# Row maxima enter the score tiles by a float32r product with a selector instead of by a 97th contraction row

**Trace summary.** One profiled execution on the slowest core, in us unless ns is written; L12 is line 12 of the kernel. 1 busy time (PEld: TensorE's weight loads), 2 busy tenths in 40 slices (PEclk: granted clock), 3 DMA queues, 4 the chain that ended last, 5 costly groups with the idle time before them and its releaser, 6 DMA issues. The chain is left out here.

```text
span 1123.1 us, 14495 instructions
## 1 busy us (share of the span) xinstructions
PE 969.4 (86%) x3938; PEld 517.2 (46%) x3939; DVE 477.3 (42%) x1250; ACT 315.6 (28%) x596; POOL 377.0 (34%) x353
## 2 busy tenths in 40 slices
PE   4798998899989998999449999289888999999993
PEld 2344544454445444445238887243333444444441
DVE  4557555766667654566443322463652000000000
ACT  1133322323333322234133333123111232222321
POOL 1543334445533353445420000340352223232231
PEclk9898998999999998999769999689999999999997
DMA  7622354334423354443233342344475455555542
GB/s 290 151 50 70 73 104 85 71 69 83 83 62 58 70 126 88 106 108 107 70 103 122 113 139 112 85 122 140 152 272 186 101 92 88 98 83 96 90 78 38
DMA packets 50815, 118.94 MB, mean 106 GB/s; under 512 B 6161, under 2 KB 6161, under 8 KB 48977
## 3 DMA queue, kind: packets, MB, share of 16 engines
q1 hardware_dynamic: 28464, 64.10, 24.5%
q0 software_dynamic: 11216, 29.76, 12.4%
q10 hardware_dynamic: 11088, 24.52, 6.3%
HBM read 47.18 MB, written 50.07 MB: 87 GB/s over the span
## 5 line engine op out<-in xcount | busy, mean ns | idle before, releaser
L789 PE MATMUL scoresT<-QT,KT 97*128 97x128 f32 (+3 forms) x512 | 174.3, 449 | 23.2 <-DMA QT<-negs 23.2
L608 ACT ACTIVATE PT<-scoresT 128x512 f32<-128x512 f32 (+1 forms) x176 | 98.4, 559 | 186.8 <-PE scoresT L791 183.6
L1203 PE MATMUL c_H<-w,c_xT 128*128 x312 | 143.6, 603 | 2.0 <-issue 0.5
L465 DVE CUSTOM_DVE_ANT_0 maxima<-maxima,masked 128x128 f32<-128x128 f32 (+3 forms) x256 | 121.4, 506 | 53.3 <-PE maxima L766 51.9
L1258 DVE TENSOR_TENSOR c_a<-c_H,c_sil 128x256 f32<-128x256 f32 x51 | 21.6, 424 | 225.7 <-ACT c_sil L1239 225.7
L789 PEld LDWEIGHTS scoresT<-QT,KT 97*128 97x128 f32 x512 | 87.1, 194 | 64.0 <-issue 29.8
L1203 PE MATMUL c_Y<-w,c_aT 128*128 (+1 forms) x204 | 96.2, 594 | 1.8 <-ACT c_aT L1245 0.9
L766 PE MATMUL maxima<-KT,QT 96*128 96x128 f32 (+3 forms) x256 | 89.8, 404 | 2.4 <-DVE negmax L465 2.0
L1203 PEld LDWEIGHTS c_H<-w,c_xT 128*128 128x128 f32 x312 | 56.1, 189 | 65.1 <-issue 64.8
L278 POOL TENSOR_TENSOR rot<-rot 128x512 f32<-128x512 f32 x16 | 20.3, 1271 | 183.9 <-DVE rot L446 183.9
L1629 POOL DMA_INDIRECT out<-c_y,tokens_cur x39 | 61.3, 1573 | 39.1 <-POOL tokens_cur L1625 32.6
(11 more groups left out here) (229 smaller groups left out, 1559.0 us busy)
## 6 DMA issues: line engine op xcount, KB each, us to landing
xn<-xs_c SPq DMA_DIRECT2D x39, 288.0 KB, 3.6
xs_c<-pad ACTq DMA_DIRECT2D x36, 288.0 KB, 7.0
QT<-rot SPq DMA_DIRECT2D x32, 256.0 KB, 5.0
w<-in_w SPq DMA_DIRECT2D x8, 1024.0 KB, 5.0
xn<-xs_b SPq DMA_DIRECT2D x19, 256.0 KB, 2.7
ys_b<-xn ACTq DMA_DIRECT2D x19, 256.0 KB, 2.1
xs_b<-pad ACTq DMA_DIRECT2D x18, 256.0 KB, 7.2
w<-in_w SPq DMA_DIRECT2D x9, 512.0 KB, 3.6
```

Source lines behind the costliest of these rows:

```text
L465: last = v.tensor_tensor_reduce(out=part, in0=part, in1=masked[:, SEQ - w:], scale=1.0, scalar=LOWEST, op0=ALU.add, op1=ALU.max, accum_out ...
L608: a.activation(PT[j][:, heads[0]:heads[-1] + 1, :], ST[i % 2][:, 0:len(heads) * w].rearrange("p (h q) -> p h q", q=w), ACT.Exp).then_inc(s ...
L789: te.matmul(ps[:, x * w:(x + 1) * w], KT[0:QROW + 1, slot, j * P:(j + 1) * P], QT[0:QROW + 1, slot, j * P:], start=(x == 0), stop=False)
L1203: last = self.nc.tensor.matmul(out, l, r, start=(c == 0 and n == 0), stop=(c == chunks - 1 and n == len(terms) - 1))
```

**Starting point.**

| what | before |
|---|---|
| time, median of 3 runs (lowest to highest) | 1118.45 us (1114.6 to 1118.49) |
| the profiled execution: its own time, its span | 1124.84 us, 1123.1 us |
| TensorE busy, 60 to 560 us (sum of its stretches) | 450 of 500 us |
| float32 score products (L789), 2 records for each | x512, mean 449 ns |
| float32r maxima products (L766), 1 record for each | x256, mean 404 ns |
| copy `negs` by ScalarE (L596), 4x512 | x16, median 588 ns |
| one DMA of `negs` into the slots, 400 to 420 us: issued, first score product that waits for it | 405.22, 410.93 us |
| VectorE memset of the row of ones (L495), 3.88 us after the start | 3.47 us |

**Task.**

```python
qf = concat([q_nope, q_pe])          # 32 + 64 = 96 per head
kf = concat([k_nope, k_pe])
scores = einsum('bnhd,bmhd->bhnm', qf, kf) * scale
scores = where(mask, scores, finfo.min)          # causal
probs  = softmax(scores)                          # subtracts the row's maximum
out    = einsum('bhnm,bmhd->bnhd', probs, vf)
x = x + out.reshape(b, n, h * V_DIM) @ Wo
```

**Change tried.** The maxima are no longer copied into the slots. The query and key slots have 96 rows in use, and each score product is followed by a second product into the same tile: a selector of 4 x 128, whose row h is ones for head h and whose other rows are zeros, against the four rows of `negs`. Both are float32r. GpSimd builds the selector at the start; the memset of the row of ones, the 16 DMAs and their semaphore are gone. The first score product now waits for ScalarE's copy, and ScalarE overwrites `negs` when the scores of the group before are complete.

```diff
-        negs = sb("negs", [GROUP, SEQ])
+        negs = sb("negs", [GROUP, SEQ], F32R)
+        select = sb("select", [GROUP, GROUP, P], F32R)
...
+        one_row = later[0:GROUP, :, 0:P]
...
-            def maxima(m):
-                sp.wait_ge(s_ts, pj.count["NEG", m])
-                first = (m % 2) * GROUP
-                sp.dma_start(QT[QROW:QROW + 1, first:first + GROUP, :], negs[:, :].unsqueeze(1)).then_inc(s_nr, 16)
...
-            maxima(0)
...
-                if n + 1 < GROUPS:
-                    maxima(n + 1)
...
+            g.memset(one_row, 0.0).then_inc(s_row, 1)
+            pool.wait_ge(s_row, 1)
+            g.affine_select(out=one_row, in_=one_row, compare_op=ALU.not_equal, fill=1.0, base=0,
+                            pattern=[[-1, GROUP], [0, P]], channel_multiplier=1).then_inc(s_row, 1)
+            pool.wait_ge(s_row, 2)
+            g.tensor_copy(select[:, :, :], one_row).then_inc(s_row, 1)
...
-            v.memset(KT[QROW:QROW + 1, :, :], 1.0).then_inc(s_row, 1)
...
             def maxima(m):
                 ps = tile("NEG", m)
                 if m > 0:
-                    act.wait_ge(s_nr, NEG_DONE * m)
+                    act.wait_ge(s_st, NF * m)
                 a.activation(negs[:, :], ps[0:GROUP, :], ACT.Copy, scale=-1.0).then_inc(s_ts, 1)
...
                 if f == 0:
-                    pe.wait_ge(s_nr, NEG_DONE * (n + 1))
+                    pe.wait_ge(s_ts, pj.count["NEG", n])
...
-                    te.matmul(ps[:, x * w:(x + 1) * w], KT[0:QROW + 1, slot, j * P:(j + 1) * P], QT[0:QROW + 1, slot, j * P:],
+                    te.matmul(ps[:, x * w:(x + 1) * w], KT[0:QK, slot, j * P:(j + 1) * P], QT[0:QK, slot, j * P:],
                               start=(x == 0), stop=False)
+                    te.matmul(ps[:, x * w:(x + 1) * w], select[:, h, :], negs[:, j * P:], start=False, stop=False)
...
-            pe.wait_ge(s_row, 1)
+            pe.wait_ge(s_row, 3)
```

More of the change, by code:

```diff
@@ L50 @@
 GROUPS = BATCH * NG
-QROW = QK
 FILLS_S = ([(0, (h,)) for h in range(GROUP)] + [(1, (h,)) for h in range(GROUP)] + [(2, (0, 1)), (2, (2, 3)), (3, (0, 1, 2, 3))])
@@ L179, in attention_block @@
         s_wo, s_wh, s_wl = sem("wo_loaded"), sem("wo_high_ready"), sem("wo_low_ready")
-        s_cst, s_row = sem("constants_ready"), sem("ones_row_ready")
+        s_cst, s_row = sem("constants_ready"), sem("selector_ready")
         s_pad = sem("pad_ready")
@@ L189, in attention_block @@
         s_qk, s_kp = [sem(f"qk_in_slots{p}") for p in range(2)], [sem(f"kpe_in_slots{p}") for p in range(2)]
-        s_nr = sem("negmax_in_slots")
         s_x = [s_x0] + [sem(f"x_loaded{b}") for b in range(1, BATCH)]
@@ L202, in attention_block @@
         QK_DONE = 16 * 4
-        NEG_DONE = 16
         @block.sync
```

**After the run.** The edit cost 9.2% of the run time.

The kernel takes 1222.01 us (median of 4 runs, 1215.35 to 1240.26) where it took 1118.13 us in the same comparison: 1.0917 times as long, with a 95% interval of 1.0862 to 1.0972. One of the four runs, 1240.26 us, was in a slower state at a lower granted clock (0.907), and the ratio leaves it out. The profiled execution is the fastest of the four. It has a span of 1213.6 us against 1123.1, so the traces explain 90.5 us of the 103.9 us between the medians.

The account below looks back on a forecast made before the run. TensorE was taken to bound the attention. Added products 48 us, less 23 (wait), 13 (clock), 2 (start) and 4 (small waits), plus 2 for returning stops: 8 us slower, 1126 us, range 1112 to 1139.

Parts of the forecast that it names:

- TensorE bounds the attention: From 60 to 560 us, where the change acts, TensorE was said to set the pace, busy nearly throughout.
- the wait for the copied maxima: First score product waiting for the maxima's copy into the slots, in 8 of 16 groups; its removal was to save 23.2 us.
- the clock: Lower TensorE clock after each such stop, about 1.7 us of work lost; eight times that, about 13 us, was to be regained.
- the wait for the next group's operands: Stops removed before the scores were to come back partly at TensorE's wait for the following group's operands, costing 2 us.
- The longer TensorE stream hides small waits: Small TensorE waits on other engines' work were to be hidden by its longer stream, giving back about 4 us.
- The start gains 2 us: Dropping the 3.47 us VectorE memset before the first statistics was to gain 2 us, limited by the load of x.
- 256 added products cost 48 us: Added float32r products on TensorE, priced by the maxima products at 3.5 us a group, 56 us in all, estimated at 48.
- a weight load that the score product in front would cover: Part of the added products' 56 us was a weight load the float32 passes in front could cover, so 48 was estimated.

**Why the prediction was wrong.**

The main cause of the loss: the 256 added products contract over 4 rows in between products of 96 rows, and each step from 96 rows to 4 and back costs TensorE about 0.3 us beside the streaming. With nothing changed in the products but the rows of the added one, filled up to 128 with zeros, the kernel took 1120.62 us instead of 1222, and 0.9943 times the kernel before (interval 0.9913 to 0.9973). In the attention, from the first score product to the end of the last output product, that took away 74 us of TensorE's work at full clock and 37 us of what the low clock cost.

Point by point:

- TensorE bounds the attention, and the wait for the copied maxima is its largest gap: right. With the added products left out, and with them the maxima in the scores, idle time fell by 21.5 us (42.8 to 21.3) where 23 were forecast, and the clock gave back 15.4 us (13 forecast). That kernel took 0.9633 of the time before.
- The stop would partly come back at the wait for the next group's operands (2 us): wrong, but small. No such wait appeared in the trace without the added products, nor with them.
- The longer TensorE stream hides small waits (4 us): too small. Idle time in the attention was 21.3 us without the added products and 10.4 us with them.
- The start gains 2 us without the memset of the row of ones: of the right size. The first statistics began at 5.93 us, when the load of x had landed, instead of 7.38, and the first score product came 3.6 us earlier; in the traces of three other kernels with this start it came 0.9 to 3.7 us earlier.
- 256 added products cost 48 us: this is the step that failed. They cost 115.9 us of work at full clock, 0.45 us each where 0.19 was forecast. The price was that of the float32r maxima products, which have 96 rows and stand among products of 97 and 128. For such a product it is near: with 128 rows the 256 added products cost 42.2 us. The prediction looked at type and columns, took the row count to be free, and so priced a product of 4 rows by one of 96. It also took 8 us off for a weight load that the score product in front would cover; in four rows that load began only with the added product, 1.00 us behind the start of a score product of 512 columns, and with 128 rows 0.48 us behind.
- The clock was counted as a gain only. It became a second loss: 41.5 us in the attention against 24.5 before, and 9.1 without the added products. It fell while TensorE's records show no gap, in one place to 0.58 for 4 us, and in 12 of 16 groups it was low right behind the tiles in which products of 96 and of 4 rows take turns at 256 and 128 columns (1.67 to 1.94 us for eight products that take 1.06 or 1.07 at full clock). With the score products of all heads put first and the added ones behind them, it fell there in no group, 5.3 us were lost to the clock, and the kernel took 1165.71 us. Taking turns alone is not enough: with the four rows in bfloat16 and the order left as it was, the clock fell there in 2 of 16 groups, and 5.4 us were lost. Why it fell stays open.

The sum as measured in the two attention stretches: 118 us more work and 17 us more lost to the clock, less 32 us of idle time, is 103 us (102.5 measured); less 3.6 us at the start and 8.3 us in the later stages, which no other kernel here shows and nothing here explains, it gives the 90.5 us between the two spans.

What a step consists of was not measured directly. Two weight loads of 0.18 to 0.19 us that are no longer hidden, one on the way to 4 rows and one back, would be about its size, and with loads 94 ns shorter (bfloat16) the price fell by about 80 ns; why they are not hidden, no record says. The Trainium skill, in "TensorEngine Tiling (Array Packing)", section "Key Properties", says that going from one tiling mode to another drains TensorE. The runs fit this in place: putting the four added products of a tile side by side saved 0.34 us for each step less, and with 128 rows nearly no price was left. That a product over 4 rows runs in such a mode is not visible in any record here.

**What to carry to other kernels.**

Price an added product by a row that has its rows, type and columns and the same neighbours; one that only shares type and columns can be off by more than twice (0.16 and 0.45 us here). A small contraction in a stream of large ones is not small: fill its rows up to 128 with zeros, or at least put the small ones side by side so that the stream goes to few rows and back once in a tile (that alone left 1.0354 of the time before). And before a removed wait is credited, see what the engine that waited is given to do in exchange: here 35 us of attention were gained, and 137 us handed back.

**What the runs showed of the hardware.**

- A step from 96 rows to 4 and back cost 0.33 to 0.34 us of TensorE's time at full clock (80 steps fewer: 26 us). The same product over 128 rows cost 0.24 us for 512 columns and 0.10 us for 128 in all, where products alike in rows and type follow one another at 0.23 us for 512.
- The weight load does not shrink with the rows: 185 ns for 4 rows of float32r on average in the changed kernel. The Trainium skill, in "TensorE: Matmul & The Clock Gate", section "LDWEIGHTS (loading the stationary operand)", has load time follow the columns, whatever the rows; the trace agrees, with 190 ns in the kernel that loads 128 rows. In bfloat16 four rows took 91 ns.
- The granted clock fell without a gap in TensorE's records: 0.58 over 4 us in which it was busy for 4.00, behind alternating products of 96 and 4 rows in float32r, and so in 12 of 16 groups. With the same products grouped it was 1.00 in that place; with the four rows in bfloat16, alternating, it fell in 2 of 16 groups. What the chip saw there stays open.
